# Preparing W for a Strassen-like product: sums and low parts shared out over three engines

**Trace summary.** The page is one execution under the profiler, slowest core; times in us unless marked ns, Lnnn a source line. Parts: engine busy times, 40 slices in busy tenths (PEclk is TensorE's granted clock), DMA queues, the critical chain, the costliest instruction groups (busy, mean ns, idle before and its releaser), DMA issues.

```text
span 781.3 us, 18510 instructions
## 1 busy us (share of the span) xinstructions
PE 717.7 (92%) x5696; PEld 710.1 (91%) x5696; DVE 596.6 (76%) x984; ACT 372.6 (48%) x628; POOL 95.7 (12%) x141
## 2 busy tenths in 40 slices
PE   4198999999999999999999999999999999999991
PEld 4198999999999999999999999999999999999991
DVE  4988778887877887778778877877787778778841
ACT  4474445545544455554445545544455455444530
POOL 1001011111110111111101111110111111101111
PEclk9689999999999999999999999999999999999996
DMA  9225778886778788777787877777688866777544
GB/s 281 68 55 111 147 165 174 179 179 140 162 153 167 156 180 181 148 155 159 150 169 169 186 170 155 152 161 153 157 179 178 164 157 152 152 169 165 127 109 107
DMA packets 227416, 121.91 MB, mean 156 GB/s; under 512 B 206915, under 2 KB 206916, under 8 KB 227398
## 3 DMA queue, kind: packets, MB, share of 16 engines
q0 software_dynamic: 18432, 67.12, 36.4%
q1 hardware_dynamic: 208962, 54.56, 35.7%
q10 hardware_dynamic: 4, 0.01, 0.0%
HBM read 88.09 MB, written 33.55 MB: 156 GB/s over the span
## 4 chain that ended last, share of the span: by engine, by line
PE 67%; DVE 18%; issue 6%; ACT 3%; DMA 2%; DVEq 1%; SPq 1%; ACTq 0%; POOL 0%
PE acc L621 24%; PE acc L628 22%; PE acc L625 20%; DVE x_lo L443 8%; ACT held L336 2%; DVE h_turned L476 2%; DMA out_sb<-in_x 1%; DVE W_lo L552 1%; DVE h_rows L470 1%; PE acc L657 1%; DVE A_raw L449 1%; DVE T_full L560 1%; SPq L214 1%; DMA T_full<-in_L_cond_W 1%; DVE hT L482 1%
## 5 line engine op out<-in xcount | busy, mean ns | idle before, releaser
L625 PE MATMUL acc<-W_lo,x_hi 128*128 128x256 f32 x1792 | 359.8, 283 | 0.0
L625 PEld LDWEIGHTS acc<-W_lo,x_hi 128*128 128x128 f32 x1792 | 298.2, 196 | 0.0
L621 PE MATMUL acc<-TA_hi,x_hi 128*128 128x256 f32 (+1 forms) x1024 | 220.7, 297 | 17.5 <-DVE TA_hi L455 17.5
L628 PE MATMUL acc<-TA_hi,x_lo 128*128 128x256 f32 (+1 forms) x1024 | 214.1, 290 | 0.0
L621 PEld LDWEIGHTS acc<-TA_hi,x_hi 128*128 128x128 f32 x1024 | 168.6, 196 | 17.7 <-issue 17.7
L621 PE MATMUL acc<-TB_hi,x_hi 128*128 128x256 f32 x768 | 158.4, 288 | 17.0 <-ACT held L336 16.9
L628 PEld LDWEIGHTS acc<-TA_hi,x_lo 128*128 128x128 f32 x1024 | 161.8, 197 | 0.0
L628 PE MATMUL acc<-TB_hi,x_lo 128*128 128x256 f32 x768 | 155.0, 283 | 0.0
L336 ACT COPY held<-acc 128x512 f32<-128x512 f32 x128 | 74.5, 582 | 161.2 <-PE acc L628 161.2
L492 DVE TENSOR_TENSOR out_sb<-acc,held 128x512 f32<-128x512 f32 x128 | 88.0, 688 | 77.7 <-PE acc L657 43.9
L621 PEld LDWEIGHTS acc<-TB_hi,x_hi 128*128 128x128 f32 x768 | 121.9, 196 | 23.2 <-issue 21.5
(11 more groups left out here) (46 smaller groups left out, 402.3 us busy)
## 6 DMA issues: line engine op xcount, KB each, us to landing
x_blk<-in_x SPq DMA_DIRECT2D x256, 128.0 KB, 6.0
out_sb<-in_x POOLq DMA_DIRECT2D x64, 512.0 KB, 6.4
out<-out_sb POOLq DMA_DIRECT2D x64, 512.0 KB, 3.7
A_raw<-in_L_cond_lora_As SPq DMA_DIRECT2D x128, 64.0 KB, 4.0
B_raw<-in_L_cond_lora_Bs SPq DMA_DIRECT2D x128, 64.0 KB, 2.1
T_full<-in_L_cond_W SPq DMA_DIRECT2D x2, 1024.0 KB, 5.5
out_sb<-in_L_cond_W SPq DMA_DIRECT2D x1, 1024.0 KB, 7.5
held<-in_L_cond_W SPq DMA_DIRECT2D x1, 1024.0 KB, 9.9
```

Source lines behind the costliest of these rows:

```text
L621: pe.matmul(acc[:, 2 * at + n, 0:OQ + n * h_columns], left(x_hi, i, kt), columns(i, kt, n, h_columns), start=first and kt == 0, stop=False ...
L625: pe.matmul(acc[:, 2 * at + n, 0:OQ], left(x_hi, i, kt), W_lo[:, i, kt, OQ * n:OQ * (n + 1)], start=False, stop=False, skip_group_check=no ...
L628: last = pe.matmul(acc[:, 2 * at + n, 0:OQ + n * h_columns // 2], left(x_lo, i, kt), columns(i, kt, n, h_columns // 2), start=False, stop= ...
```

**Timings so far.**

| | before |
|---|---|
| time, median of 3 runs | 783.35 us (783.26 to 784.77) |
| profiled execution: time / span | 783.1 / 781.3 us |
| busy PE / DVE / ACT / POOL | 717.7 / 596.6 / 372.6 / 95.7 us |
| TensorE 0 to 22 us: busy, granted clock | 11.70 us, 1.00 |
| TensorE 22 to 40 us | 0.51 us, 0.58 |
| TensorE 40 to 46 us | 6.00 us, 0.56 |
| TensorE 46 to 59 us | 12.82 us, 1.00 |
| TensorE 59 to 68.3 us | 6.62 us, 0.82 |
| TensorE 68.3 to 100 us | 31.22 of 31.70 us, 1.00 |

**Task.**

```python
# x: [128, 64, 1024] f32, itok: [128] int32 in 0..23
# W: [1024, 1024], b: [1024], lora_As: [32, 1024, 16], lora_Bs: [32, 16, 1024]
base = einsum('bti,oi->bto', x, W) + b
h    = einsum('bti,bir->btr', x, lora_As[itok])
out  = x + base + 2.0 * einsum('btr,bro->bto', h, lora_Bs[itok])
```

**Modification.**

- Loads: the slot numbers go first, the A rows of window 0 stand ahead of the third and fourth quarter of W.
- GpSimd takes, for window 0, the four sums of x and the low parts of the first four x operands; the sum S3_T3 of W (from copies in SBUF); and the low parts of S4_B22 and S3_T3 (from a new copy of B22 in SBUF).
- ScalarE and VectorE work half operand by half operand, in the order of the products; A_low of window 0 comes before the later sums.
- B22 is copied to SBUF by ScalarE; the second-half piece of B21 is turned into banks 6-7, its other piece into banks 2-3 after the first product.
- In window 0, VectorE does B_low and h_split ahead of turn_x and sum_x of window 1, and ScalarE makes the high parts of window 1 after both h copies.

```diff
-        W_banks = [0, 4, 0, 4]
+        W_pieces = [[(0, 0), (1, 2)], [(0, 4), (1, 6)], [(0, 0), (1, 2)], [(1, 6), (0, 2)]]
...
+def x_sums():
+    A11, A12 = x_turned[:, 0, 0:UH], x_turned[:, 0, UH:U]
+    A21, A22 = x_turned[:, 1, 0:UH], x_turned[:, 1, UH:U]
+    return [(x_sum[:, 0], A21, A22, ALU.add), (A21, A11, A21, ALU.subtract),
+            (x_sum[:, 1], x_sum[:, 0], A11, ALU.subtract), (x_sum[:, 2], A12, x_sum[:, 1], ALU.subtract)]
...
 # SyncE
+sp.dma_start(slots[:, :], slots_dram).then_inc(slots_loaded, 16)
 load_W(B11)
 load_x_blocks(0)
 load_W(B12)
-sp.dma_start(slots[:, :], slots_dram).then_inc(slots_loaded, 16)
-load_W(B22)
-load_W(B21)
 sp.wait_ge(slots_loaded, 16)
 of = slots_of(0)
 load_A(0, of)
+load_W(B22)
+load_W(B21)
 load_B(0, of)
...
 # GpSimd (late_low(i, hi_at, h) waits W_hi_done >= hi_at, then W_lo = T_full - high part)
+for i, (to, a, b, op) in enumerate(x_sums()):
+    if i > 0:
+        pool.wait_ge(x_sum_done, i)
+    pool.tensor_tensor(to, a, b, op).then_inc(x_sum_done, 1)
+first_x_low(A11_B11); first_x_low(S1_T1)
+for h in range(2):
+    kt = slice(2 * h, 2 * h + 2)
+    pool.wait_ge(W_copied, 5 + h)
+    pool.tensor_tensor(T_full[:, S3_T3, kt], T_full[:, S4_B22, kt], T_full[:, S3_T3, kt], ALU.subtract
+                       ).then_inc(T3_done, 1)
+first_x_low(A12_B21); first_x_low(A22_T4)
+pool.wait_ge(T_done, 4)
+for h in range(2):
+    late_low(S4_B22, 7 + h, h)
+for h in range(2):
+    late_low(S3_T3, 13 + h, h)
...
 # ScalarE
-W_copy(B11, S1_T1); W_high(B11, A11_B11); W_copy(B12, S3_T3); bias
-x_high(A11_B11 .. A22_T4); W_high(B22, S4_B22); T_high(0, S1_T1); W_high(B21, A12_B21)
-A_high(0); T_high(2, S2_T2); T_high(3, A22_T4); x_high(S2_T2, S4_B22); T_high(1, S3_T3)
+W_copy and W_high of B11 by halves; x_high(A11_B11, S1_T1); bias; x_high(A12_B21, A22_T4)
+W_copy(B12, S3_T3, h), T_high(S1_T1, h) for h in 0, 1; A_high(0)
+W_copy(B22, S4_B22) x2; W_high(B21, A12_B21) x2; T_high(S4_B22) x2
+T_high(A22_T4) x2; T_high(S2_T2) x2; x_high(S2_T2, S4_B22); T_high(S3_T3) x2
...
 # VectorE
-turn_x(0); sum_x(0); W_low(B11); T_sum(0, S1_T1); bias; T_sum(1, S3_T3); T_sum(2, S2_T2)
-W_low(B22, S4_B22); x_low(A11_B11); T_low(S1_T1); x_low(S1_T1); T_sum(3, A22_T4)
-W_low(B21, A12_B21); x_low(A12_B21); x_low(A22_T4); A_low(0)
-T_low(A22_T4); T_low(S2_T2); x_low(S2_T2); x_low(S4_B22); T_low(S3_T3)
+turn_x(0); W_low(B11); bias; T_sum(S1_T1) x2; A_difference(0); A_low(0)
+T_sum(S2_T2, h), T_low(S1_T1, h) for h in 0, 1
+T_sum(A22_T4) x2; W_low(B21, A12_B21) x2; T_low(A22_T4) x2; T_low(S2_T2) x2
+x_low(S2_T2); x_low(S4_B22)
...
 # TensorE (turn_W now takes one half at a time)
-for n in range(4): turn_W(n)
+B11 and B12, both halves; B22, each half after W_lo_done 1, 2
+wait W_copied 4, T_done 2; turn_W(B21, 0)
 # window 0
+pe.wait_ge(W_copied, 5)
 product(A11_B11, p, b)
+pe.wait_ge(W_copied, 6)
+turn_W(B21, 1)
...
 # window(p, b) on VectorE
+first = isinstance(p, int) and p == 0
+if first:
+    B_low(p)
+    h_split(p)
 if exists(p + 1):
     turn_x(p + 1)
-B_low(p)
+if not first:
+    B_low(p)
 if exists(p + 1):
     sum_x(p + 1)
-h_split(p)
+if not first:
+    h_split(p)
```

More of the change, by code:

```diff
@@ L127, in cond_resid_lora @@
         T_done = sem("T_done")
+        T3_done = sem("T3_done")
+        late_lo_done = sem("late_lo_done")
         slots_loaded = sem("slots_loaded")
@@ L297, in _, with first_x_low, late_low @@
             assert done[0] == CONSTANTS
+            pool.wait_ge(constants_set, CONSTANTS)
+            pool.wait_ge(x_turned_done, 2)
+            for i, (to, a, b, op) in enumerate(x_sums()):
+                if i > 0:
+                    pool.wait_ge(x_sum_done, i)
+                pool.tensor_tensor(to, a, b, op).then_inc(x_sum_done, 1)
+            def first_x_low(i):
+                pool.wait_ge(x_hi_done, i + 1)
+                pool.tensor_tensor(x_lo[:, i], x_source(i), x_hi[:, i].bitcast(F32), ALU.subtract
+                                   ).then_inc(x_lo_done, 1)
+            late_lows = [0]
+            def late_low(i, hi_at, half):
+                pool.wait_ge(W_hi_done, hi_at)
+                kt = slice(2 * half, 2 * half + 2)
+                if late_lows[0] > 0:
+                    pool.wait_ge(late_lo_done, late_lows[0])
+                late_lows[0] += 1
+                pool.tensor_tensor(W_lo[:, i, kt], T_full[:, i, kt], right_hi(i, kt).bitcast(F32), ALU.subtract
+                                   ).then_inc(late_lo_done, 1)
+            pool.wait_ge(x_sum_done, 4)
+            first_x_low(A11_B11)
+            pool.wait_ge(x_lo_done, 1)
+            first_x_low(S1_T1)
+            pool.wait_ge(x_lo_done, 2)
+            for h in range(2):
+                kt = slice(2 * h, 2 * h + 2)
+                pool.wait_ge(W_copied, 5 + h)
+                if h > 0:
+                    pool.wait_ge(T3_done, h)
+                pool.tensor_tensor(T_full[:, S3_T3, kt], T_full[:, S4_B22, kt], T_full[:, S3_T3, kt], ALU.subtract
+                                   ).then_inc(T3_done, 1)
+            pool.wait_ge(T3_done, 2)
+            first_x_low(A12_B21)
+            pool.wait_ge(x_lo_done, 3)
+            first_x_low(A22_T4)
+            pool.wait_ge(x_lo_done, 4)
+            pool.wait_ge(T_done, 4)
[3 more added lines that the diff above has]
+                late_low(S3_T3, 13 + h, h)
             for p in range(PAIRS):
@@ L335, in copy_out @@
                     act.wait_ge(out_done, (p - 1) * 4 + read + 1)
+                else:
+                    act.wait_ge(W_turned, 8)
                 return nc.scalar.copy(held[:, HELD_OF[what]].rearrange("p (h o) -> p h o", h=2), slot(at)[:, :, 0:OQ])
@@ L356, in window @@
                 B_high(p, 2 * Q)
-                if exists(p + 1):
+                first = isinstance(p, int) and p == 0
+                if exists(p + 1) and not first:
                     x_high(A11_B11, p + 1)
@@ L360, in window @@
                 copy_h(p, A12_B21, Y_OF[b], 0, 1).then_inc(copied, 1)
-                if exists(p + 1):
+                if exists(p + 1) and not first:
                     x_high(A12_B21, p + 1)
                 copy_h(p, A22_T4, V, 1, 1).then_inc(copied, 1)
+                if first:
+                    for i in (A11_B11, S1_T1, A12_B21):
+                        x_high(i, 1)
                 if exists(p + 1):
@@ L370, in window, with W_high, W_copy, T_high @@
                     x_high(S4_B22, p + 1)
[L372 to L392, removed]
+            def W_high(n, i, at):
+                h, bank = W_pieces[n][at]
+                act.wait_ge(W_turned, n * 2 + at + 1)
+                nc.scalar.activation(right_hi(i, slice(2 * h, 2 * h + 2)), acc[:, bank:bank + 2], ACT.Copy
+                                     ).then_inc(W_hi_done, 1)
+            def W_copy(n, i, at):
+                h, bank = W_pieces[n][at]
+                act.wait_ge(W_turned, n * 2 + at + 1)
+                nc.scalar.copy(T_full[:, i, 2 * h:2 * h + 2], acc[:, bank:bank + 2]).then_inc(W_copied, 1)
+            def T_high(i, h):
+                kt = slice(2 * h, 2 * h + 2)
+                nc.scalar.activation(right_hi(i, kt), T_full[:, i, kt], ACT.Copy).then_inc(W_hi_done, 1)
             for n in range(2):
                 act.dma_start(B_raw[P - Q + n:P - Q + n + 1, 0, :], bias_dram).then_inc(bias_loaded, 16)
-            W_copy(B11, S1_T1)
-            W_high(B11, A11_B11)
-            W_copy(B12, S3_T3)
+            for at in range(2):
+                W_copy(B11, S1_T1, at)
+                W_high(B11, A11_B11, at)
+            for i in (A11_B11, S1_T1):
+                x_high(i, 0)
             act.wait_ge(bias_loaded, 32)
@@ L401, in _ @@
             nc.scalar.activation(B_split[BIAS, 0], B_raw[BIAS, 0], ACT.Copy).then_inc(bias_done, 1)
[L402 to L406, removed]
-            A_high(0)
-            T_high(2, S2_T2)
-            T_high(3, A22_T4)
+            x_high(A12_B21, 0)
+            x_high(A22_T4, 0)
+            for h in range(2):
+                W_copy(B12, S3_T3, h)
+                act.wait_ge(T_done, h + 1)
+                T_high(S1_T1, h)
+            A_high(0)
+            for h in range(2):
+                W_copy(B22, S4_B22, h)
+            for at in range(2):
+                W_high(B21, A12_B21, at)
+            for h in range(2):
+                act.wait_ge(W_copied, 5 + h)
+                T_high(S4_B22, h)
+            for at, h in enumerate((1, 0)):
+                act.wait_ge(T_done, 5 + at)
+                T_high(A22_T4, h)
+            for h in range(2):
+                act.wait_ge(T_done, 3 + h)
+                T_high(S2_T2, h)
             x_high(S2_T2, 0)
             x_high(S4_B22, 0)
-            T_high(1, S3_T3)
+            for h in range(2):
+                act.wait_ge(T3_done, h + 1)
+                T_high(S3_T3, h)
             windows(act, window)
@@ L428, in sum_x @@
             def sum_x(p):
-                A11, A12 = x_turned[:, 0, 0:UH], x_turned[:, 0, UH:U]
```

(93 more changed lines are left out.)

**Estimate beforehand.** TensorE bounds the kernel from its second window, VectorE the head, where alone the change acts. The last product of window 0 starts at 59.5 us instead of 65.2, gaining 5.7 us: 777.6 us, range 774 to 781.5.

**Outcome.** New time over old: 1.004, so close to no change.

The change made the kernel slower: 786.64 us (median of 7 runs, 786.04 to 786.93) against 783.32 us for the kernel before, run beside it (7 runs, 782.63 to 784.77). The ratio is 1.004, 95% interval 1.0028 to 1.0051. The profiled execution has a span of 785.0 us, 3.7 us more than the 781.3 us of before.

The account below looks back on a forecast made before the run.

Parts of the forecast that it names:

- VectorE sets the head: Before the last product of window 0: VectorE's chain, run earlier, lets that product start at 59.5 us instead of 65.2.
- best case: Last product of window 0: earliest forecast start, 57 us instead of 65.2, a best case of 8 us.
- the last part of the chain: VectorE, window 0: h_split, turn, sums and low parts, 11.5 us, from h columns in SBUF at 45 to 51 us.
- Turns with GpSimd: Between 25 and 45 us: some six GpSimd passes of 2.2 us delay VectorE, eating 5 us; chance about one half.
- GpSimd's own passes: GpSimd in window 0: estimated 1.1 us for 512 columns, 2.2 for 1024; last low parts near 45 to 50 us.
- Later windows only shift: After window 0: later windows only shift, with a gain of 5.7 us at its last product.
- The strongest way to end slower: Window 0: GpSimd passes twice the estimate hold VectorE; last two products wait past 68 us, giving 786 us; slower 0.06.

**Why the prediction was wrong.**

Forecast was a gain of 5.7 us, with a faster kernel at 86%; measured was a loss of 3.3 us, 786.64 us, above the whole range forecast (774 to 781.5). The main cause: GpSimd's passes that read SBUF and VectorE's passes with two inputs in SBUF took turns, and the second engine's waiting made its passes longer. With GpSimd's eight later passes (two sums, six low parts) replaced by fills of about the same length that read nothing, the kernel took 776.53 us instead of 786.64; seven VectorE passes over 128x1024 fell from 19.8 to 8.4 us in sum, and the last product of window 0 started 10.0 us sooner.

- *VectorE sets the head, and what counts is when its chain ahead of the last product of window 0 ends.* Right as to the engine and the chain, missed as to where the chain starts. With the fills, so without the turns, that product started at 56.69 us, where the forecast had 57 for its best case; the first product was forecast near 25 us and started at 24.86 with the whole change. The forecast let the last part of the chain (11.5 us) begin when the h columns of the fourth product are in SBUF, at 45 to 51 us. Its length was right, 11.7 us; its start was not. With the fills the columns came at 45.0 us and VectorE took them at once, but with the whole change they were there at 48.9 us and VectorE, still at the stretched passes of its list, took them only at 54.96.
- *Turns with GpSimd, at even odds, would eat 5 us of a best case of 8.* This is the step that failed: a term far too small. The mechanism was named, but its price was 11.4 us in VectorE's passes and 10.0 us at the last product. Six passes of GpSimd with 2.2 us each, the forecast's own figures, are 13 us, of which only 5 were charged, and that at even odds. At its measured price the best case of 57 us becomes 67 (66.67 measured), later than the 65.2 of the kernel before. In the trace, where both engines have such passes ready, a VectorE pass of 1.15 us takes 3.4 us, about its own time and a whole GpSimd pass, and each GpSimd pass is longer by about a VectorE one (6.66 us for two). The Trainium skill, "SBUF — State Buffer", section "Who interferes with whom", says that such instructions contend and that the port pair that the two engines share is an exclusive lock; the trace agrees (3.41 us against 1.22 when GpSimd only writes). It also says that a VectorE instruction with at most one SBUF input, outside the 2-port modes, does not contend with GpSimd; the trace agrees there too (2.34 us for two passes with one input in PSUM, beside GpSimd's passes, as before the change).
- *GpSimd's own passes take 1.1 us for 512 columns and 2.2 for 1024.* Good enough: 1.28 us for 512 alone, and a turn of both engines is 3.3 us, of which VectorE's pass is 1.15. Its last low part was done at 48.9 us, within the 45 to 50 forecast.
- *Later windows only shift, so the gain at the last product is the gain in time.* This left out TensorE's clock. With the change TensorE idled 6.31 us before the last product, that product ran at the 1.2 GHz level (granted clock 0.50), and this cost 2.1 us. With 50 matmuls whose results nothing reads put into the gap, it ran at the full clock and the kernel took 784.93 us, 1.7 us less. So about 1.4 us of the loss is the late chain, about 2 us the clock. The gap is mostly not the work of the turns but of the new order in window 0: with the fills it was still 5.62 us, and that product took 4.5 us from its start to the copy of its output, against 3.4 before the change and 5.5 with it. With the turns kept and window 0 in its old order it was 0.5 us. Why the low clock lasted through the whole product after the gap of 6.31 us and through about half of it after the gap of 5.62 us stays open.
- *The strongest way to end slower: GpSimd passes twice as slow as estimated, giving 786 us.* This is not what happened: GpSimd was about as fast as estimated, and the kernel was slower all the same. That 786.64 us is close to the 786 forecast for this case is chance: GpSimd did hold VectorE up, as in that case, but at its normal speed, and after 20 us no wait of TensorE ended on GpSimd.
- *The parts of the change other than GpSimd.* Undoing the new order of window 0 alone gave 785.43 us, 1.2 us less than the whole change by the medians, with runs that overlap. That order moves TensorE's idle time to just before the last product and does not shorten the list that this product waits for. With GpSimd's eight passes done by VectorE and all else kept, the kernel took 783.26 us, the same as before the change (ratio 0.9997, 0.9988 to 1.0007).

**What to carry to other kernels.**

Before giving elementwise work to GpSimd, look at where VectorE's operands lie in that stretch: beside passes with two SBUF inputs, GpSimd's pass was here added to VectorE's time rather than taken from it (3.4 us instead of 1.2), and since it is the slower one, it cost more than it relieved; beside passes with one input in PSUM it added nothing (2.34 us for two, as before). Such a wait shows as longer instructions and not as idle time, so compare the mean length of a form before and after rather than the waits. And when work is moved earlier on a waiting TensorE, ask where its idle time goes: gathered in front of a product on the critical path, it cost that product its clock as well (5.5 us instead of 3.2).

**What the runs showed of the hardware that was not expected.**

- Where both engines had such passes ready, they alternated pass by pass: VectorE passes of 1.15 us started 3.34 and 3.30 us apart (25.98, 29.32, 32.62 us), GpSimd's two took 6.66 us together.
- A `scalar_tensor_tensor` on 2 partitions seems to be held as well: it took 2.03 us beside GpSimd's sums of x, against 1.28 us before the change, and the sum that came behind it took 2.13 us, where the others took 1.27 to 1.29. By their start and end the two fit in turns; no run took one of them away. If it is so, working on only 2 of 128 partitions spared neither. (Timeline with the whole change:)

```profile
15.66 2.03 DVE L651 SCALAR_TENSOR_TENSOR B_split<-B_split,bias_part,B_raw 2x1024 fp32r<-2x1024 f32 x1 [0.97 <-ACT B_split L464]
16.69 2.13 POOL L315 TENSOR_TENSOR x_sum<-x_turned,x_sum 128x512 f32<-128x512 f32 x1
```

- A fill of 128x1024 by GpSimd took 1.0 us (1.99 for two) and did not lengthen VectorE's two-input passes: 1.22 us beside the fills, 1.22 us with GpSimd at rest.
